# One more pair of tiles per chunk split on VectorE through PSUM, in place of an unsplit pair

**Profile.** How to read it: one execution, slowest core, us unless ns; L and a number is a source line. 1 busy time by engine, 2 the same in 40 slices (tenths; PEclk the granted TensorE clock), 3 DMA queues, 4 the chain that set the end, 5 groups by cost and what they waited for, 6 DMA issues and landing times.

```text
span 743.6 us, 8487 instructions
## 1 busy us (share of the span) xinstructions
PE 691.0 (93%) x2276; PEld 432.8 (58%) x2276; DVE 612.3 (82%) x421; ACT 415.6 (56%) x548; POOL 603.2 (81%) x383
## 2 busy tenths in 40 slices
PE   0374989999999999999999999999999999999998
PEld 0121656666666666666666666666666666666664
DVE  1257479999999999999999999999999999997860
ACT  1113465666665566566666556656666655665442
POOL 5623969999999999999999999999999997666550
PEclk9986899999999999999999999999999999999999
DMA  5678999999999988888898888888889888744200
GB/s 139 179 180 200 219 218 210 202 206 208 197 205 214 211 193 189 199 191 196 196 218 201 191 191 185 199 192 200 191 191 218 207 192 191 179 100 100 56 0 1
DMA packets 78173, 133.03 MB, mean 179 GB/s; under 512 B 42238, under 2 KB 45566, under 8 KB 70094
## 3 DMA queue, kind: packets, MB, share of 16 engines
q1 hardware_dynamic: 72624, 128.06, 77.0%
q0 software_dynamic: 5120, 2.63, 2.1%
q10 hardware_dynamic: 414, 2.17, 0.9%
HBM read 95.07 MB, written 4.20 MB: 134 GB/s over the span
## 4 chain that ended last, share of the span: by engine, by line
PE 86%; POOL 5%; DMA 4%; issue 2%; SPq 2%; ACT 0%; POOLq 0%
PE acc L441 38%; PE acc L446 15%; PE acc L447 15%; PE acc L448 15%; DMA fields<-rows 3%; POOL rows L409 3%; POOL zl L397 2%; PE acc L715 1%; SPq L473 1%; DMA idx_base<-idx_base_dram 1%; DMA rows<-table_dram,idx_slot 0%; SPq L498 0%; PE xr L710 0%; PE xr L707 0%; SPq L478 0%
## 5 line engine op out<-in xcount | busy, mean ns | idle before, releaser
L397 POOL TENSOR_TENSOR zl<-z,zh 128x1024 fp32r<-128x1024 f32 x186 | 442.8, 2390 | 49.5 <-ACT zh L309 46.2
L441 PE MATMUL acc<-z,raw 128*128 128x512 f32 (+1 forms) x728 | 350.9, 603 | 37.3 <-DVE z L366 37.3
L366 DVE TENSOR_TENSOR z<-xr,h 128x2048 f32<-128x2048 f32 (+1 forms) x160 | 297.3, 1860 | 39.6 <-ACT xr L292 20.7
L309 ACT ACTIVATE zh<-z 128x1024 fp32r<-128x1024 f32 x186 | 196.8, 1058 | 149.0 <-DVE z L366 99.4
L441 PEld LDWEIGHTS acc<-z,raw 128*128 128x128 f32 (+1 forms) x728 | 139.9, 193 | 144.0 <-issue 127.7
L446 PE MATMUL acc<-zh,w1h 128*128 128x512 f32 x384 | 204.2, 532 | 12.1 <-POOL zl L397 12.1
L409 POOL DMA_INDIRECT rows<-table_dram,idx_slot x160 | 155.1, 969 | 33.1 <-issue 28.6
L366 DVE TENSOR_TENSOR z<-xr,r 120x2048 f32<-120x2048 f32 x64 | 126.5, 2015 | 38.8 <-DMA r<-fields 29.1
L447 PE MATMUL acc<-zh,w1l 128*128 128x512 f32 x384 | 153.5, 400 | 0.0
L448 PE MATMUL acc<-zl,w1h 128*128 128x512 f32 x384 | 153.1, 399 | 0.0
L446 PEld LDWEIGHTS acc<-zh,w1h 128*128 128x128 f32 x384 | 73.3, 191 | 58.2 <-issue 28.7
(11 more groups left out here) (36 smaller groups left out, 175.3 us busy)
## 6 DMA issues: line engine op xcount, KB each, us to landing
x<-fields SPq DMA_DIRECT2D x32, 1280.0 KB
h<-hd SPq DMA_DIRECT2D x128, 256.0 KB, 5.9
r<-fields SPq DMA_DIRECT2D x32, 768.0 KB
s<-fields SPq DMA_DIRECT2D x64, 192.0 KB
r<-fields SPq DMA_DIRECT2D x32, 192.0 KB
s<-fields SPq DMA_DIRECT2D x64, 48.0 KB
rows<-table_dram,idx_slot POOLq DMA_INDIRECT x160
fields<-rows SPq DMA_DIRECT2D x32, 80.0 KB
```

The lines of the kernel that those rows point to most:

```text
L309: act.activation(zh[0:p, at, :, :], source, ACT.Copy).then_inc(high_done, 1)
L366: dve.tensor_tensor(to, x, other, ALU.mult).then_inc(mul_done, 1)
L397: pool.tensor_tensor(zl[0:p, at, :, :], z[0:p, z_slot(k, first):z_slot(k, first) + 2, :], zh[0:p, at, :, :].bitcast(f32), ALU.subtract).th ...
L441: mm = pe.matmul(acc, raw[:, place * S0:(place + 1) * S0], z[0:p, z_slot(k, b), :], start=start, stop=stop)
```

**Starting point.**

- time, median of 3: 746.08 us (744.7 to 746.3)
- profiled execution: 745.41 us, span 743.6 us
- granted TensorE clock: 0.981 of full speed
- busy share of the span: TensorE 93%, VectorE 82%, GpSimd 81%, ScalarE 56%
- VectorE, one chunk (400.42 to 420.94 us): 20.52 us, idle 0.62 + 0.70 (ScalarE) + 0.17 (issue)
- VectorE waits for ScalarE, 320 to 628 us: 10.6 us for xr, 10.5 us for direct, over 15 chunks
- GpSimd subtraction of a pair: 2390 ns
- ScalarE rounding of a pair: 1058 ns from z, 1019 ns from zv

**Reference program.**

```python
e = jnp.stack([tbl_f[ids[:, f]] for f in range(40)], axis=1)   # (512, 40, 32)
h0 = relu(einsum('bid,bjd,ijs->bsd', e, e, W0) + b0[None, :, None])
next_hidden, direct0 = h0[:, :64, :], h0[:, 64:, :]
direct1 = relu(einsum('bid,bjd,ijs->bsd', e, next_hidden, W1) + b1[None, :, None])
z = sum(concatenate([direct0, direct1], axis=1), axis=-1)
h = relu(concatenate([z, dense_ctx], axis=1) @ W_top1 + b_top1)
h = relu(h @ W_top2 + b_top2)
y = h @ W_top3
```

**Patch.** The fourth step of a chunk (layer 1, n=3) had an unsplit pair (tiles 0 and 1) and a pair split by GpSimd (tiles 2 and 3), all from one product of four tiles. It now makes the product of tiles 2 and 3 into z and that of tiles 0 and 1 into zv. GpSimd splits the first pair as before, and VectorE splits the second behind the product of the fifth step. The order of the tiles in the weights and the number of split weights follow from PERIOD.

```diff
-    dict(layer=1, n=3, products=[("S", 0, 4)], units=[("N", 0, 2), ("P", 2, 2)]),
+    dict(layer=1, n=3, products=[("S", 2, 2), ("V", 0, 2)], units=[("P", 2, 2), ("V", 0, 2)]),
...
-LOW_AFTER = {2: 1, 3: 2}
+LOW_AFTER = {2: 1, 3: 2, 4: 3}
```

**Forecast.** The prediction took TensorE to bound the kernel before and VectorE to set the pace after, at 20.36 us per chunk; with buffer waits about 20.7, times 32 chunks plus 6 us: 752 us, range 740 to 766.

**Effect.** New time over old: 1.0208, so slower.

| | before | after |
|---|---|---|
| time, median | 745.39 us (743.97 to 746.3) | 760.50 us (759.5 to 762.28) |
| profiled execution, its span | 745.41, 743.6 us | 762.28, 760.5 us |
| two chunks (one body), steady | 41.28 us | 42.41 us |
| TensorE busy, 320 to 600 us | all the time | 98.7% |

The changed kernel takes 1.0208 times as long (95% interval 1.0188 to 1.0228), 15.1 us more. A body grows by 1.13 us, and there are 13 between 116 and 653 us of the run before: 14.7 us of the 15.1.

The account below looks back on a forecast made before the run.

Parts of the forecast that it names:

- TensorE's saving: On TensorE, a split pair costs 1.40 us against 1.72 unsplit: 0.32 us off each chunk, alone 10 us over 32 chunks.
- The chunk before: Steady chunk of the kernel before: about 20.5 us, TensorE never idle, VectorE working some 19.03 of 20.52 us.
- VectorE's added work: On VectorE, one product becomes two and a subtraction is added: 1.33 us more per chunk, 20.36 us without idle.
- The wait for a buffer: At a body's first two pairs, ScalarE waits for TensorE and VectorE for ScalarE: 0.2 to 0.5 us per two chunks.
- The tail that the prediction named on this side: Slow end of the range: the buffer wait costs over 1 us per body, taking the kernel toward 766 us.
- 20.7 us per chunk: Forecast steady chunk of the changed kernel, some 0.15 to 0.2 us more than before, times 32: plus 6 us.
- The strongest way to the other side: ScalarE's waits on VectorE vanish, the buffer wait hides: chunk 20.3 to 20.35 us, kernel about 740 us; faster given 0.22.

**Why the direction was right and the size wrong.**

**The main cause.** The changed kernel is 15.1 us slower because of the order in which its four pair buffers are reused. A body of two chunks now rounds 18 pairs, the buffers are counted anew in each body, and 18 divided by 4 leaves a remainder of two: the first two pairs of a body take the buffers of the last two of the body before. With the same work and four buffers in an order where nothing is reused before the third pair, the kernel took 743.27 us instead of 760.50; with a fifth buffer 740.35 us. With that early reuse alone put into the kernel before, it took 756.95 us instead of 744.71.

**How the early reuse costs time.** ScalarE may round the first pair of a body only after TensorE has ended the last pair but one of the body before (416.79 us), and the second only after the last (419.04 us). From there the third pair needs two roundings of 1.0 us, a gather that GpSimd issues first, and its subtraction of 2.41 us, and is ready at 423.99 us:

```profile
418.05 2.37 POOL L397 TENSOR_TENSOR zl<-z,zh 128x1024 fp32r<-128x1024 f32 x1 [1.06 <-ACT zh L309]
420.58 0.98 POOL L409 DMA_INDIRECT rows<-table_dram,idx_slot  x1 [0.16 <-issue]
421.58 2.41 POOL L397 TENSOR_TENSOR zl<-z,zh 128x1024 fp32r<-128x1024 f32 x1
```

TensorE meanwhile, from 418.88 us, has an unsplit pair and two split ones: 1.72 + 1.40 + 1.40 = 4.5 us. It would take up the third pair at 423.40 us, 0.59 us before that is ready. In the changed kernel's TensorE timeline (start, us, line) the step from the second pair to the third shows it:

```profile
422.94 0.39 PE L447 MATMUL acc<-zh,w1l 128*128 128x512 f32 x1
423.17 0.40 PE L448 MATMUL acc<-zl,w1h 128*128 128x512 f32 x1
424.04 0.50 PE L446 MATMUL acc<-zh,w1h 128*128 128x512 f32 x1 [0.48 <-POOL zl L397]
424.38 0.39 PE L447 MATMUL acc<-zh,w1l 128*128 128x512 f32 x1
```

Two steps take 0.87 + 0.34 us in place of 0.23 each: 0.74 us lost, though only 0.48 are shown as idle. Counted in the same way, the two pairs of the fourth step lose 0.27 (split by GpSimd) and 0.28 us (split by VectorE), and in the second chunk two of GpSimd's pairs lose 0.17 and 0.27 us. Together that is 1.73 us per body, against 42.41 - 40.64 = 1.77 us, where 40.64 us is a body of the same TensorE work in which no step is lost (measured with a fifth buffer and one GpSimd subtraction per chunk cut to 32 of 512 columns). Not all of it is the early reuse: with a fifth buffer, GpSimd's pair of the fourth step still loses 0.2 us in each chunk. That the other losses come from the lead over TensorE that the engines lost at the edge of the body is argued from their place, not tested.

The Trainium skill's "Perfetto Trace Analysis", in "Optimization Strategy", says that a gap that keeps coming back on the engine that should be full can mean too little room for the next tile. The trace agrees on the gap, 0.48 us at the third pair of each body; but the same four buffers in another order gained 17 of the 20 us that a fifth one gained.

**TensorE's saving, right.** The prediction said that a split pair costs TensorE 0.32 us less than an unsplit one. With the early reuse gone and GpSimd relieved in that way, a body took 40.64 us instead of 41.28: 0.64 for two chunks.

**The chunk before, read too short.** The prediction put a chunk of the kernel before at 20.5 us, from one chunk of VectorE's timeline. The next one takes 20.75 us:

```profile
420.94 2.29 DVE L366 TENSOR_TENSOR z<-xr,h 128x2048 f32<-128x2048 f32 x1
...
441.69 2.29 DVE L366 TENSOR_TENSOR z<-xr,h 128x2048 f32<-128x2048 f32 x1 [0.17 <-issue]
```

The mean is 20.64 us, and the prediction's own prices give the same: 11 unsplit tiles at 0.86 and 16 split ones at 0.70 us are 20.66 us.

**VectorE's added work, right, but not what sets the pace.** The prediction gave VectorE 1.33 us more and 20.36 us per chunk, and said that it sets the pace. In the changed kernel the second chunk of a body, where VectorE doesn't wait, takes 20.33 us. But taking 1.0 us per chunk off VectorE (one of its subtractions cut to 32 of 512 columns), early reuse kept, moved a body only from 42.41 to 42.37 us; its wait behind ScalarE grew from 1.11 to 3.07 us. VectorE was late because it was made to wait.

**GpSimd, left out.** The prediction had no term for it. Its subtractions and gathers fill 20.52 us per chunk with their small issue gaps, more than VectorE's 20.36 or TensorE's 20.32. Without the early reuse it held the body at 41.04 us, so of TensorE's 0.64 us only 0.24 came through; with one of its subtractions per chunk cut as well (2.41 to 0.33 us), the body took 40.64 us.

**The wait for a buffer, the step that failed.** The prediction saw the reuse of the last two buffers, and its chain from TensorE over ScalarE to VectorE, and priced it at 0.2 to 0.5 us per body. VectorE's idle time there is 1.11 + 0.41 us, and the whole effect, against the kernel with a fifth buffer, is 42.41 - 41.04 = 1.37 us per body. So this term of the sum was too small by about three to seven times. The estimate followed the wait to VectorE alone and left out the way over GpSimd to the third pair, where TensorE itself, the engine that sets the pace, loses 0.74 us. The forecast was 6 us more where 15.1 were measured, 752 instead of 760.5 us; the range held it. The tail that the prediction named on this side, the buffer wait costing over 1 us per body and the kernel going toward 766 us, is what came.

**The direction, in part luck.** The prediction's terms don't add up to its 20.7 us per chunk. Two chunks of 20.36 us and a wait of 0.2 to 0.5 us are 40.92 to 41.22 us per body, or 20.46 to 20.61 per chunk. Against the 20.52 us that it took for the chunk before, that is between 2 us less and 3 us more over the kernel, not 6 more; against the true 41.28 us per body it is a gain of 1 to 6 us. The forecast of a slower kernel stood on the sign of a wait that it had seen, and on a sum and a starting value that were both off in the same direction.

**The strongest way to the other side** was that the buffer wait hides and the kernel takes about 740 us. In the changed kernel it didn't hide. With the early reuse taken out the kernel took just that: 740.35 us with a fifth buffer.

**What stays open.** Relieving VectorE and GpSimd one at a time, early reuse kept, gave 756.74 and 756.25 us. Both at once wasn't tried; the 0.74 us at the third pair stood in both, so it should stay. With the early reuse alone in the kernel before, a body grew by 0.88 us, nearly all of it at the third pair; of the further 1.0 us that the changed kernel loses behind it some 0.4 us are GpSimd's own pace, and what makes the rest, and why neither relief gave it back, isn't shown. Nor was it tried what moving GpSimd's gathers, one of which stands ahead of the third pair's subtraction, would give back.

**What to carry to other kernels.**

When a change alters the number of uses of a rotating buffer per loop body, write down, for each use, how many uses back its buffer was last taken, across the loop's edge too. A remainder in that division means that some buffer comes back early, a dependence that no list of durations shows. Price it where the chain comes back to the bounding engine, by comparing the chain's latency with that engine's work in the meantime, and try the order of the buffers before their number: here four in another order gained 17 us.

When three engines are within 1% of each other (20.32, 20.36 and 20.52 us per chunk here), a saving on one is worth only the distance to the next, and a lead lost once per body may not be won back: here relief of one engine at a time, by 1.0 or 2.1 us per chunk, gave back at most 0.31 us of a body's 1.77.

**What was not expected of the hardware and its trace.**

- The waits in the trace named the wrong engine at the decisive place: 2.47 us were put down to VectorE's product, which had ended 2.3 us before the rounding began. With GpSimd's subtraction of the fourth step cut short, the same wait was put down to TensorE:

```profile
412.36 1.06 ACT L309 ACTIVATE zh<-z 128x1024 fp32r<-128x1024 f32 x1 [2.17 <-PE acc L449]
```

- A shown idle time of 0.48 us on TensorE went with 0.74 us lost from start to start, and waits of 0.45 us of the weight loads with 0.27 us. Starts, compared with the 0.23 us of the fed stream, gave a sum that closed; the shown idle times didn't.
- An engine can be full without showing it: in the kernel with five buffers GpSimd shows 94% busy between 320 and 600 us (91% in the changed kernel, where it waits at the edge of a body), and the rest is gaps of 0.16 to 0.30 us around its gathers, which come back in each chunk.
